# Reordering VectorE in the cross attention's step and GpSimd at the start of a layer

## The edit

Cross attention: in a step DVE now normalises tile s+4 first, then takes the statistics of tile s+5 (before: of s+4, after `add_y`), then runs `add_y`; the statistics are one tile further ahead, and so is POOL's inverse deviation, which also comes ahead of `rstd_out`. For the index that runs one past the end `xr` gets a 33rd, zeroed tile. Layers: POOL finishes the first unit before it folds the squares of the second, and DVE sums the second unit's squares after that unit's products.

```diff
-        xr = sb("xr", [P, TILES, DM])
+        xr = sb("xr", [P, TILES + 1, DM])
...
+            pool.memset(xr[:, TILES, :], 0.0).then_inc(S("p_const"), 1)
...
             def x_step(i, k):
                 s = 4 * i + k
+                if x_within(i, k, 5):
+                    rstd_x(s + 5, k + 5)
                 if x_after_first(i, k):
                     rstd_out(s - 1)
-                if x_within(i, k, 4):
-                    rstd_x(s + 4, k + 4)
                 if x_within(i, k, 3):
                     head_by_head(s + 3, k + 3)
...
+            rstd_x(4, 4)
             run_x_steps(pool, x_step)
...
                 fold_squares(0, 0)
-                for u in range(2):
-                    fold_squares(u + 1, (u + 1) % 2)
-                    inverse_norms(u, u)
-                    normalise(u, u, first=True)
+                inverse_norms(0, 0)
+                normalise(0, 0, first=True)
+                fold_squares(1, 1)
+                fold_squares(2, 0)
+                inverse_norms(1, 1)
+                normalise(1, 1, first=True)
...
             def x_step(i, k):
                 s = 4 * i + k
+                if x_within(i, k, 4):
+                    norm_x(s + 4, k + 4)
+                if x_within(i, k, 5):
+                    stats_x(s + 5, k + 5)
                 if x_after_first(i, k):
                     add_y(s - 1)
-                if x_within(i, k, 4):
-                    stats_x(s + 4, k + 4)
                 if x_within(i, k, 3):
                     evac_qv(s + 3, k + 3)
                 if x_within(i, k, 1):
                     x_sums(s + 1, k + 1)
-                if x_within(i, k, 4):
-                    norm_x(s + 4, k + 4)
                 if x_within(i, k, 2):
                     x_max(s + 2)
...
+            stats_x(4, 4)
             x_sums(0, 0)
             run_x_steps(dve, x_step)
...
                 rotated(l, 1, 1, src=RB)
-                sum_squares(l, 1, 1, first=True)
                 direct(l, 1, src=RB)
                 add_products(l, 1, 1, first=True, src=RB)
+                sum_squares(l, 1, 1, first=True)
                 rotated(l, 2, 0)
```

More of the change, by code:

```diff
@@ L357, in _ @@
             pool.memset(xc[:, :], 0.0).then_inc(S("shifted_cleared"), 1)
-            pool.wait_ge(S("p_const"), 6)
+            pool.wait_ge(S("p_const"), 7)
             def inverse_deviation(rs, var, eps, rstd, t):
@@ L490, in _ @@
             act.sem_inc(S("const_done"), 1)
-            act.wait_ge(S("p_const"), 6)
+            act.wait_ge(S("p_const"), 7)
             act.activation(tgates[:, :], gates[:, :], ACT.Tanh).then_inc(S("gates_ready"), 1)
@@ L1074, in norm_out @@
                                   ALU.subtract, ALU.mult).then_inc(S("x_out"), 1)
+            dve.wait_ge(S("p_const"), 7)
             dve.wait_ge(S("v_cleared"), 1)
```

## The program it belongs to

```python
# cross attention: x normalised, q from x, k and v from ctx, 16 heads of 8, window 32
xn = layernorm(x)
sim = where(full_mask, (q * scale) @ k.T, finfo.min)
x = x + tanh(g_xattn) * (softmax(sim) @ v @ W_o.T + b_o)
# the stack starts from layernorm(x); six times:
q, k, v = split(shift_tokens(h) @ Wqkv)           # 16 heads of 64
q = l2norm(q) * qs;  k = l2norm(k) * ksc          # sums of squares, inverse roots
q, k = rotary(q), rotary(k)
h = h + (softmax(q @ k.T * 8, local mask) @ v) @ Wo
h = h + mlp(layernorm(shift_tokens(h)))           # gelu-gated
out = x + tanh(g_ffn) * h
```

## The kernel as it stood

| what | value |
|---|---|
| median of three runs (lowest to highest) | 3615.62 us (3615.39 to 3615.98) |
| the profiled execution, its span | 3615.1 us, 3613.2 us |
| busy over the span | PE 92%, DVE 85%, POOL 76%, ACT 55% |
| cross attention, 42 to 365 us | PE busy 217.02, DVE 243.49, ACT 118.06, POOL 111.06 of 323 us |
| one step of it: the first addition of finishing a tile on DVE starts at | 204.26 and 214.11 us, 9.85 apart |
| layer 0, 365 to 912 us | PE busy 519.81, DVE 471.87, POOL 449.35 of 547 us |

### Its profile

The page is one execution under the profiler, slowest core; times in us unless marked ns, Lnnn a source line. Parts: engine busy times, 40 slices in busy tenths (PEclk is TensorE's granted clock), DMA queues, the critical chain, the costliest instruction groups (busy, mean ns, idle before and its releaser), DMA issues.

```text
span 3613.2 us, 120006 instructions
## 1 busy us (share of the span) xinstructions
PE 3330.2 (92%) x45756; PEld 2744.2 (76%) x45756; DVE 3073.7 (85%) x4962; ACT 1975.1 (55%) x3753; POOL 2762.8 (76%) x1952
## 2 busy tenths in 40 slices
PE   4776899999999999999999999999999998999997
PEld 3565688887788887788887788887788887788886
DVE  4887799996899996899996899996899996899996
ACT  1333565664556654565664556654565654556653
POOL 2333888885888885888884888884888884888883
PEclk8877899999999999999999999999999999999999
DMA  1000000000000000000000000000000001000001
GB/s 41 8 7 28 12 12 10 7 10 28 12 11 10 8 9 28 13 10 11 7 9 28 15 8 10 7 10 29 15 8 10 7 10 35 9 7 10 9 8 51
DMA packets 149009, 52.26 MB, mean 14 GB/s; under 512 B 124860, under 2 KB 147264, under 8 KB 148032
## 3 DMA queue, kind: packets, MB, share of 16 engines
q1 hardware_dynamic: 148928, 51.03, 5.6%
HBM read 23.85 MB, written 2.10 MB: 7 GB/s over the span
## 4 chain that ended last, share of the span: by engine, by line
PE 57%; ACT 15%; DVE 13%; issue 9%; POOL 4%; DVEq 1%; POOLq 0%; SPq 0%; ACTq 0%; DMA 0%
PE banks L649 36%; PE banks L785 10%; PE banks L774 7%; DVE t L1121 6%; ACT prob L560 6%; ACT sq L556 5%; ACT sq L552 2%; PE banks L703 1%; DVE x_l L1028 1%; PE banks L747 1%; POOL frs L466 1%; DVE x_p L1227 1%; DVE x_nm L1015 1%; ACT x_qm L614 1%; PE banks L899 1%
## 5 line engine op out<-in xcount | busy, mean ns | idle before, releaser
L432 POOL TENSOR_TENSOR rinv<-rinv,neghalf 128x16 f32<-128x16 f32 x384 | 1124.0, 2927 | 32.0
L442 POOL TENSOR_TENSOR qk<-t,rinv 128x1024 f32<-128x1024 f32 x384 | 732.0, 1906 | 30.1
L552 ACT ACTIVATE sq<-banks 128x512 f32<-128x512 f32 x385 | 231.3, 601 | 945.0 <-PE banks L649 944.6
L424 POOL TENSOR_TENSOR sq<-sq 128x512 f32<-128x512 f32 x384 | 493.8, 1286 | 286.1 <-ACT sq L556 286.1
L649 PE MATMUL banks<-wqkv_hi,xs_hi 128*128 128x512 f32 (+1 forms) x1538 | 594.6, 387 | 19.1 <-POOL wqkv_lo L409 4.2
L649 PE MATMUL banks<-wqkv_hi,xs_lo 128*128 128x512 f32 (+1 forms) x1538 | 524.6, 341 | 0.0
L649 PE MATMUL banks<-wqkv_lo,xs_hi 128*128 128x512 f32 (+1 forms) x1538 | 523.8, 341 | 0.0
L1106 DVE TENSOR_TENSOR t<-banks,tab 128x1024 f32<-128x1024 f32 x385 | 467.9, 1215 | 20.1 <-ACT sq L556 20.1
L1112 DVE TENSOR_TENSOR banks<-banks,tab 128x1024 f32<-128x1024 f32 x384 | 473.3, 1233 | 12.6
L1121 DVE TENSOR_TENSOR t<-banks,t 128x1024 f32<-128x1024 f32 x384 | 467.9, 1219 | 1.0
L785 PE MATMUL banks<-ident,qk 128*128 128x128 f32 x3072 | 441.9, 282 | 23.2 <-POOL qk L442 23.2
(11 more groups left out here) (122 smaller groups left out, 6264.2 us busy)
## 6 DMA issues: line engine op xcount, KB each, us to landing
wcur<-in_L_ffn_Wqkv_dram SPq DMA_DIRECT2D x7, 1536.0 KB, 6.4
xc<-xf SPq DMA_DIRECT2D x193, 32.0 KB
xc<-xf SPq DMA_DIRECT2D x386, 15.8 KB
wide<-xf SPq DMA_DIRECT2D x48, 128.0 KB
wide<-xf SPq DMA_DIRECT2D x96, 63.0 KB
wcur<-in_L_ffn_Wo_dram SPq DMA_DIRECT2D x7, 512.0 KB, 7.7
xr<-in_x_dram SPq DMA_DIRECT2D x4, 512.0 KB, 6.4
ctxs<-in_ctx_dram SPq DMA_DIRECT2D x32, 64.0 KB, 1.7
```

The source lines that it names most:

```text
L424: pool.tensor_tensor(sq[:, k, :, :, 0:DH // 2], sq[:, k, :, :, 0:DH // 2], sq[:, k, :, :, DH // 2:DH], ALU.add).then_inc(S("a_fold"), 1)
L432: pool.tensor_tensor(rinv[:, k, :, :], rinv[:, k, :, :], neghalf[:, :].rearrange("p (a b) -> p a b", a=2), ALU.pow).then_inc(S("a_rinv"), 1)
L442: pool.tensor_tensor(qk[:, k, :, :, :], t1[:, k, :, :, :], rinv[:, k, :, :].unsqueeze(3).to_broadcast([P, 2, HH, DH]), ALU.mult).then_inc( ...
L552: act.activation(sq[:, k, 0, :, :], src[:, 0, :].rearrange("p (h d) -> p h d", d=DH), ACT.Square).then_inc(S("a_sq_q"), 1)
```

## Timing with the edit

Faster: a run takes 1.7% less time than it did.

The changed kernel takes 3552.88 us (median; 3551.34 to 3553.55), the kernel before beside it 3615.55 us: ratio 0.9827, 95% interval 0.9813 to 0.9841, 62.7 us faster. The profiled executions have spans of 3549.5 and 3613.2 us.

The account below looks back on a forecast made before the run. No engine is full in the cross attention; a loop through PE and DVE sets the step. Gains of 49 us there and 14 us at layer starts make 63: 3615.6-63 = 3552 us, 8 times in 10 between 3538 and 3567.

Parts of the forecast that it names:

- Main cause: Cross attention step: normalisation and statistics leave DVE's path from y addition to x_o for its idle 1.31 us; 49 us gained.
- That GpSimd held the normalisation up: Cross attention: normalisation takes 1.16 us beside POOL's x_qm, ending just as it ends, against 0.34 us when POOL is quiet.
- The path loses 1.16 + 0.6 = 1.75 us in each of 28 steps; the step falls from 9.85 to about 8.1: Cross attention: normalisation (1.16 us) and statistics with aggregation and gaps (about 0.6) leave the path, 49 us in all.
- the 49 us: Cross attention's forecast gain: 1.75 us off the path in each of 28 steps.
- So little more can come; PE's own work is close behind, about 7.9: Cross attention step: after the fall to about 8.1 us, PE's in-order work (about 7.9 by estimate) and ACT's loop are close.
- a danger: Cross attention: TensorE's clock falling from 0.78 to 0.5 throughout makes 339 us of PE work, about 3632 us in total.
- About 2.4 us in each of six layers, 14 us: Layer starts: earlier first-unit inverse norms remove DVE's 2.48 us idle before the row maxima, about 2.4 us per layer.

## Looking back

### Why the prediction was right, and where its steps were not

The forecast was 3552 us, with a range of 3538 to 3567; 3552.9 us was measured, 0.983 of the time before. The total was right, and partly because errors cancelled.

**Main cause: right.** In the cross attention's step VectorE's normalisation and statistics lay between the addition of y and x_o, while VectorE idled later for TensorE. Moved ahead of that addition, and there clear of x_qm, GpSimd's spreading of q over the heads, they shorten the mean of 27 steps from 9.56 to 7.70 us, 50.4 of 63.7 us of the two traces. The new order of the cross attention alone gave a ratio of 0.9865, where both halves gave 0.9827. With the normalisation alone put back this stage grew by 17.2 us, with the statistics alone by 10.3 us.

**That GpSimd held the normalisation up: right.** The forecast read the normalisation's 1.16 us as a hold-up by x_qm. In the kernel before with the normalisation only moved behind the row maxima, still on the path, it took 0.34 us and not 1.16, and the kernel 0.9947 of its time.

**"The path loses 1.16 + 0.6 = 1.75 us in each of 28 steps; the step falls from 9.85 to about 8.1": sum right, step wrong.** The kernel has two kinds of step. Where TensorE runs the transpositions of x_o and of the probabilities and the multiplication for y at the lower of its two levels (1.2 and not 2.4 GHz; the eight transpositions of the probabilities take 1.91 and not 1.04 us), the loop through TensorE sets the time: 9.85 us before, 8.14 after, 1.71 us less, as forecast. Where they run at the higher one VectorE's own sequence sets it: 8.66 us before, with a wait of 0.13 us for y, and 7.55 after, with none. There only what VectorE no longer spends counts, the hold-up of 0.82 us and about 0.3 us of gaps, that 0.13 among them, 1.11 us together. The forecast took one slow step of before for all of them. Against this, slow steps became rarer: 14 of 27 took 9.8 us or more before and ten had part of the wait, and one in four is slow after. The two terms do not add either: putting the normalisation alone back cost the stage 17.2 us, the statistics alone 10.3, together 27.5, and putting both back costs 51.8. With the normalisation in its old place the stage was still 34.6 us shorter than before, with the statistics behind the y addition 41.5. That the 49 us came so near the 51.8 measured for the stage is in part luck.

**"So little more can come; PE's own work is close behind, about 7.9": wrong.** The 7.9 us was an estimate, and no row stands behind it. Three steps in four go at 7.5 to 7.6 us, and what bounds them is VectorE, which then has no wait for y.

**The clock was left out of the gain.** The prediction used it only as a danger. The stage's granted clock rose from 0.79 to 0.86, and TensorE's idle time over the 27 steps fell from about 73 to 45 us in the traces. That a higher clock is worth time by itself was shown on the kernel before: with six matmuls a step in TensorE's idle time, one wait ahead of them and the rest unaltered, 19 of 27 steps took 8.6 to 8.7 us, where three had, and the kernel took 0.9958 (0.9941 to 0.9974) of its time. The Trainium skill, "TensorE: Matmul & The Clock Gate", section "HAM oscillation — how this bites in real kernels", describes an engine that drops to its lower clock in its waits again and again, there for DMA; the traces agree in the alternation, with steps at 0.81 beside steps at 0.98, and here the waits are for VectorE, 2.24 us in such a slow step. How the gain divides between order and clock is worked out from the steps' lengths, and no run fixed the clock in the changed kernel: priced at the higher level the order is worth 27 x 1.11 = 30 us and fewer slow steps the other 20; priced at the lower level the order is worth 27 x 1.71 = 46 us and the clock 4.

**"About 2.4 us in each of six layers, 14 us": right for five, wrong for the first.** Between layers the new order gained 2.5 us each time (95.95 to 93.47 us). In layer 0 the waits that were to go were small (1.01 us for the second unit's squares, 0.38 us before the row maxima, where the layer that the forecast was read from had 5.2 and 2.48). There the first unit's projection waited 4.24 us for the split weights and the second unit's followed 3.3 us behind it; in the second layer they are 6.6 us apart. Layer 0 lost 1.1 us in the pair of traces. The layers' new order alone gave a ratio of 0.9976 (0.9967 to 0.9986), about 9 us; in the pair of traces this half is worth 12.4 - 1.1 = 11.3. The overestimate here (14 us) and the underestimate of the cross attention (49 us, where its stage came out 51.8 shorter) cancelled. How large the loss in layer 0 is stays open: from the last y addition to the second unit the old order took 40.1 to 41.1 us in four traces, the new one 41.1 to 42.1. No trace has a gain there.

### What to carry to other kernels

Look for the engine's work that lies between what it waits for and what others wait for, and move what needs neither into its idle time; take the operand one stage ahead if it must be ready sooner. When one operation is longer in one place than its twin in another (1.16 against 0.34 us), look which other engine's instruction ends with it before counting it as work. Read several steps of a loop, at either level of the clock: a forecast from one step has the right size only for that kind, and a wait seen at one layer's start need not be there at the first one's. In a loop whose engine changes its clock, look at which matmuls the lower level falls on, and not at the mean.

### What the runs showed that was not expected

- Adding work made the kernel faster: six 128x128 matmuls per step in TensorE's idle time lifted the granted clock of a step from 0.84 to 1.00 and took 15.5 us off the stage.
- The clock's level alternates in a regular rhythm: in the changed kernel one step in four takes 8.14 us and three take 7.5 to 7.6. With the statistics put back behind the y addition it is ten of 27 at 8.6 to 8.8 us, though the same matmuls run.
- A step's mean granted clock does not tell its length. In the kernel before, two steps in a row at 0.87 took 8.66 and 9.85 us; the clock over the matmuls for y was 1.00 in one and 0.51 in the other.
- A wait moved from one engine to another can cost the clock: at the start of the first layer TensorE, fed earlier, then waited 3.1 us for VectorE, and its next matmuls took 0.63 us and not 0.39. At the second layer's start it waited 2.1 us; there these matmuls took 0.63 us in both kernels.
